# Eight graphs side by side at each state node, and the first LSTM's gates as three float32r products

**Profile.** The page is one execution under the profiler, slowest core; times in us unless marked ns, Lnnn a source line. Parts: engine busy times, 40 slices in busy tenths (PEclk is TensorE's granted clock), DMA queues, the critical chain, the costliest instruction groups (busy, mean ns, idle before and its releaser), DMA issues.

```text
span 837.5 us, 15410 instructions
## 1 busy us (share of the span) xinstructions
PE 805.8 (96%) x4872; PEld 517.8 (62%) x4872; DVE 704.6 (84%) x1795; ACT 593.3 (71%) x1186; POOL 68.9 (8%) x58
## 2 busy tenths in 40 slices
PE   8999999999999999999999999999999977999984
PEld 7667677567757765776567657765675653333542
DVE  5678989888988898898889888998989986677995
ACT  4777777767776677767776777677776762990498
POOL 0000000000000000000000000000000001000674
PEclk9999999999999999999999999999999999999998
DMA  6000010201120012001100110011010110344244
GB/s 214 29 26 2 1 55 22 76 1 36 43 77 0 25 50 75 0 25 50 63 12 25 50 45 31 26 51 51 1 51 2 51 41 36 100 142 133 77 163 188
DMA packets 17691, 44.94 MB, mean 54 GB/s; under 512 B 2032, under 2 KB 3184, under 8 KB 17520
## 3 DMA queue, kind: packets, MB, share of 16 engines
q1 hardware_dynamic: 17648, 44.39, 14.9%
HBM read 27.61 MB, written 16.78 MB: 53 GB/s over the span
## 4 chain that ended last, share of the span: by engine, by line
PE 77%; issue 9%; DVE 9%; ACT 3%; SPq 1%; POOL 0%; DMA 0%; ACTq 0%; DVEq 0%; POOLq 0%
PE gate_bank L812 15%; PE gate_bank L813 15%; PE gate_bank L797 9%; PE gate_bank L828 6%; PE gate_bank L838 6%; PE back_bank L770 3%; PE front_bank L735 3%; PE front_bank L741 3%; PE front_bank L729 3%; PE front_bank L724 3%; DVE bn L1022 3%; PE gate_bank L821 3%; ACT z L940 2%; PE back_bank L778 1%; PE back_bank L780 1%
## 5 line engine op out<-in xcount | busy, mean ns | idle before, releaser
L812 PE MATMUL gate_bank<-h_hi,w_hi 128*128 128x256 f16 (+2 forms) x528 | 165.2, 313 | 5.1 <-DVE h_lo L1115 4.8
L813 PE MATMUL gate_bank<-h_hi,w_lo 128*128 128x256 f16 (+2 forms) x528 | 164.6, 312 | 0.0
L890 ACT ACTIVATE gate_i<-gate_bank,lstm_bias 128x256 f32<-128x256 f32 (+2 forms) x176 | 99.9, 572 | 71.1 <-PE gate_bank L838 58.7
L890 ACT ACTIVATE gate_o<-gate_bank,lstm_bias 128x512 f32<-128x512 f32 (+2 forms) x176 | 99.7, 571 | 35.5 <-PE gate_bank L838 21.1
L828 PE MATMUL gate_bank<-h_lo,w_hi 128*128 128x256 f16 (+2 forms) x384 | 117.7, 306 | 0.0
L1099 DVE SCALAR_TENSOR_TENSOR gate_f<-gate_o,gate_f 128x512 f32<-128x512 f32 (+2 forms) x176 | 95.1, 540 | 23.7 <-ACT gate_f L896 22.9
L812 PE MATMUL gate_bank<-s_hi,w_hi 128*128 128x256 f16 (+2 forms) x384 | 112.5, 301 | 0.5 <-DVE s_hi L1112 0.5
L813 PE MATMUL gate_bank<-s_hi,w_lo 128*128 128x256 f16 (+2 forms) x384 | 112.4, 301 | 0.0
L890 ACT ACTIVATE gate_g<-gate_bank,lstm_bias 128x256 f32<-128x256 f32 (+2 forms) x176 | 100.2, 569 | 6.3 <-PE gate_bank L838 3.3
L838 PE MATMUL gate_bank<-s_lo,w_hi 128*128 128x256 f16 (+2 forms) x384 | 102.4, 302 | 0.0
L896 ACT ACTIVATE gate_f<-cell 128x512 f32<-128x512 f32 (+2 forms) x176 | 88.8, 510 | 16.2 <-DVE cell L1090 9.8
(11 more groups left out here) (162 smaller groups left out, 1573.3 us busy)
## 6 DMA issues: line engine op xcount, KB each, us to landing
x_front<-in_x SPq DMA_DIRECT2D x16, 512.0 KB, 4.4
rows_sb<-in_x SPq DMA_DIRECT2D x16, 512.0 KB, 3.3
x_kept<-normed_sb SPq DMA_DIRECT2D x16, 512.0 KB, 2.7
z<-x_kept SPq DMA_DIRECT2D x16, 512.0 KB, 3.6
out<-z SPq DMA_DIRECT2D x15, 512.0 KB, 3.1
z<-in_wr SPq DMA_DIRECT2D x1, 1536.0 KB, 6.5
out<-z SPq DMA_DIRECT2D x2, 256.0 KB, 2.2
wih_sb<-in_wih SPq DMA_DIRECT2D x1, 192.0 KB, 2.4
```

Source lines behind the costliest of these rows:

```text
L812: mm(dst, w[0], v[0], start=start, stop=False)
L813: mm(dst, w[1], v[0], start=False, stop=False)
L890: ins = activation(acts[gate][h][:, 0:n], gate_bank[h][bank_of(job, gate)][:, 0:n], ACT.Tanh if gate == "g" else ACT.Sigmoid, bias=lstm_bi ...
```

**Starting point.**

| | us |
|---|---|
| median of 3 runs | 840.4 (840.08 to 840.74) |
| the profiled execution | 839.27 |
| its span in the trace | 837.5 |
| TensorE (PE) busy | 805.8 (96%) |
| TensorE weight loads (PEld) busy | 517.8 (62%) |
| VectorE (DVE) busy | 704.6 (84%) |
| ScalarE (ACT) busy | 593.3 (71%) |
| PE's share of the chain that ended last | 77% |

**Reference program.**

```python
h = relu(einsum('ts,bsh->bth', adj, x @ Wg0 + bg0))
h = relu(einsum('ts,bsh->bth', adj, h @ Wg1 + bg1))
for p in range(1, 5):
    nw = T // p
    wins = h[:, :nw * p, :].reshape(B * nw, p, H)
    last = lstm_last(Wih[p - 1], Whh[p - 1], bih[p - 1], bhh[p - 1], wins)   # gates i, f, g, o; zero start
    h = h.at[:, arange(nw) * p + (p - 1), :].set(last.reshape(B, nw, H))
x = layernorm(x + h)
# second network: mix by A_hat, linear 128 -> 256, batch norm, relu, linear 256 -> 128, batch norm
x = layernorm(x + second(x, adj))
```

**Patch.** The state of a half is laid out as [feature, node, 8], so that eight graphs stand side by side at each node. The first LSTM's input h1 and its weights are split into a rounded float32r part and a remainder; each gate becomes three float32r products (high x high, low x high, high x low). h1's remainder is a new VectorE operation ("low") behind each mix1, which reads PSUM; it shares its memory with h0T, so lin0's bias addition now waits for the previous half's first LSTM. The splits of the recurrent weights, one LSTM at a time, are spread over the first half's LSTMs. The warm-up products are 8 of 512 float16 columns in place of 24 of 200 float32r columns. Some scratch tiles of the last stage share memory with a gate tile, and the planner's offsets are set anew (left out here).

```diff
-        wih1_sb = sb("wih1_sb", [P, 3, P])
+        wih1_hi = sb("wih1_hi", [P, 3, P], F32R)
+        wih1_lo = sb("wih1_lo", [P, 3, P], F32R)
...
+        h0T_at = nc.sbuf_base
         h0T = sb("h0T", [P, 2, BANK])
-        h1T = sb("h1T", [P, 2, BANK])
+        h1_lo = nc.alloc_sbuf_tensor_at("h1_lo", [P, 2, BANK], F32R, offset=h0T_at)
+        h1_hi = sb("h1_hi", [P, 2, BANK], F32R)
...
-        h_hi = two("h_hi", [P, 2, P, 4], F16)
-        h_lo = two("h_lo", [P, 2, P, 4], F16)
+        h_hi = two("h_hi", [P, P, GB], F16)
+        h_lo = two("h_lo", [P, P, GB], F16)
...
-            return t[:, :, k:k + p * (nw - 1) + 1:p, :]
+            return t[:, k:k + p * (nw - 1) + 1:p, :]
...
-            pe.wait_ge(sem_zeros, 2)
-            for _ in range(3 * WARM_UP):
-                mm(gate_bank[0][0][:, 0:200], zeros[:, 0:P], zeros[:], start=True, stop=True)
+            pe.wait_ge(sem_zeros, 1)
+            keep_warm(gate_bank[0][0], WARM_UP)
...
-                        mm(to, h_hi[h][:, n, :, b], ident16[:], start=True, stop=False)
-                        ins = mm(to, h_lo[h][:, n, :, b], ident16[:], start=False, stop=True)
+                        mm(to, h_hi[h][:, :, 4 * n + b], ident16[:], start=True, stop=False)
+                        ins = mm(to, h_lo[h][:, :, 4 * n + b], ident16[:], start=False, stop=True)
...
-                    signal(mm(to[:], wih1_sb[:, GATES_FIRST.index(gate), :], h1T[:, k, :], start=True, stop=True),
-                           op, h)
+                    w = [t[:, GATES_FIRST.index(gate), :] for t in (wih1_hi, wih1_lo)]
+                    mm(to[:], w[0], h1_hi[:, k, :], start=True, stop=False)
+                    mm(to[:], w[1], h1_hi[:, k, :], start=False, stop=False)
+                    signal(mm(to[:], w[0], h1_lo[:, k, :], start=False, stop=True), op, h)
...
+            first_half = {
+                ("lin0", "biased", 1): split_input_weights,
+                ("mix1", "low", 1): scale_ahat,
+                (LSTM_JOBS[0], "new"): lambda: split_weights(0),
+                (LSTM_JOBS[1], "low"): lambda: split_weights(1),
+                (LSTM_JOBS[2], "low"): lambda: split_weights(2),
+                (LSTM_JOBS[3], "low"): prepare_back,
+            }
...
+                elif op[1] == "low":
+                    n = op[2]
+                    wait(dve, ("mix1", "out", n), g, h)
+                    signal(ve.scalar_tensor_tensor(out=h1_lo[:, n, :].rearrange("p (t b) -> p t b", b=4),
+                                                   in0=front_to(g, h, n)[:].rearrange("p (b t) -> p t b", b=4),
+                                                   scalar=0.0, in1=h1_hi[:, n, :].bitcast(F32).rearrange("p (t b) -> p t b", b=4),
+                                                   op0=ALU.max, op1=ALU.subtract), op, h)
...
+                    if stage == "lin0":
+                        wait_earlier(dve, (LSTM_JOBS[n], "gate", "o"), g, h, 1)
...
-                        hi, lo = (t[h][:, k].rearrange("p t b -> p (t b)") for t in (h_hi, h_lo))
+                        hi, lo = (t[h][:, :, 4 * k:4 * k + 4] for t in (h_hi, h_lo))
+                        f = f.rearrange("p (t b) -> p t b", b=4)
```

More of the change, by code:

```diff
@@ L1 @@
+import math
 from contextlib import ExitStack
@@ L9 @@
 F16 = mybir.dt.float16
+F32R = mybir.dt.float32r
 ALU = mybir.AluOpType
@@ L39, in matmul_us @@
     return passes * (columns / 2.4 + 2.5) / 1e3
-def seen_us(columns, passes):
-    return passes * (columns / 2.3 + 2.5) / 1e3
+ROUNDED_US = 0.235
 MIX_US = 2 * matmul_us(2 * P + 7, 1)
@@ L79, in front_stage @@
                        ("ACT", (stage, "out", n), scalar_us(BANK, 0) + (0.04 if stage == "lin0" else 0), after))
-            bank_free = (stage, "biased" if stage == "lin0" else "out", n)
+            if stage == "mix1":
+                ops.append(("DVE", (stage, "low", n), vector_us(BANK), [(stage, "out", n)]))
+            bank_free = (stage, {"lin0": "biased", "mix1": "low"}.get(stage, "out"), n)
     return ops
@@ L104, in lstm_stage @@
             for gate in gates:
-                after = [("mix1", "out", job[2])] if gate == "i" else []
+                after = [("mix1", "low", job[2])] if gate == "i" else []
                 after += [(prev, "act", gate)] if job[2] == 1 else []
-                ops.append(("PE", (job, "gate", gate), WIDE_US, after))
+                ops.append(("PE", (job, "gate", gate), 3 * ROUNDED_US, after))
         elif job[2] == 0:
             for gate in gates:
-                ops.append(("PE", (job, "gate", gate), seen_us(n, 3), [(prev, "low")]))
+                ops.append(("PE", (job, "gate", gate), matmul_us(n, 3), [(prev, "low")]))
         else:
             for gate in "igf":
-                ops.append(("PE", (job, "input", gate), seen_us(n, 3), [(prev, "act", bank_reader(prev, gate))]))
+                ops.append(("PE", (job, "input", gate), matmul_us(n, 3), [(prev, "act", bank_reader(prev, gate))]))
             for gate in "ig":
@@ L118, in lstm_stage @@
             ops.append(("PE", (job, "gate", "f"), matmul_us(n, 3), []))
-            ops.append(("PE", (job, "input", "o"), seen_us(n, 3), [(job, "act", "i")]))
+            ops.append(("PE", (job, "input", "o"), matmul_us(n, 3), [(job, "act", "i")]))
             ops.append(("PE", (job, "gate", "o"), matmul_us(n, 3), []))
         for gate in gates:
-            ops.append(("ACT", (job, "act", gate), scalar_us(n, 1), [(job, "gate", gate)]))
+            after = [(LSTM_JOBS[0], "hidden")] if gate == "o" and job == LSTM_JOBS[1] else []
+            ops.append(("ACT", (job, "act", gate), scalar_us(n, 1), [(job, "gate", gate)] + after))
             if gate == "g":
@@ L141, in back_stage @@
             after = [("back", "residual", 0)] if n and not wide else [(LSTM_JOBS[-1], "low")]
-            ops.append(("PE", ("back", "tokens", n, i), matmul_us(P, 4), after if i == 0 else []))
+            ops.append(("PE", ("back", "tokens", n, i), matmul_us(P + 12, 4), after if i == 0 else []))
         ops.append(("DVE", ("back", "residual", n), vector_us(BANK), [("back", "tokens", n, 1)]))
@@ L178, in signal_of @@
         return "front_product"
+    if what == "low":
+        return "front_low"
     return "front_biased" if what == "biased" or op[0] == "lin1" else "front_out"
@@ L194 @@
 EARLIER = {
-    ("mix0", "product", 0, 0): ((1, ("mix1", "out", 1)), (5, ("back", "z", 3))),
+    ("mix0", "product", 0, 0): ((1, ("mix1", "low", 1)), (5, ("back", "z", 3))),
     ("mix1", "out", 0): ((1, (LSTM_JOBS[0], "gate", "o")),),
     ("mix1", "out", 1): ((1, (LSTM_JOBS[1], "gate", "o")),),
+    ("lin0", "biased", 0): ((1, (LSTM_JOBS[0], "gate", "o")),),
+    ("lin0", "biased", 1): ((1, (LSTM_JOBS[1], "gate", "o")),),
     (LSTM_JOBS[0], "gate", "i"): ((2, (LSTM_JOBS[-1], "act", "o")),),
@@ L219 @@
 AHEAD_OP = {
[L220 to L282, removed]
@@ L283 @@
-    ('PE', 'odd', (('lstm', 4, 3), 'input', 'g')): -0.1,
-    ('DVE', 'back', ('back', 'residual', 0)): -0.25,
-    ('DVE', 'back', ('back', 'stats', 0)): -0.4,
[L286 to L292, removed]
@@ L293 @@
-    ('DVE', 'back', ('back', 'z_stats', 3)): 0.15,
+    ('ACT', 'front', ('mix0', 'out', 0)): -0.95,
+    ('PE', 'front', ('mix0', 'product', 1, 0)): -1.3,
+    ('ACT', 'front', ('mix0', 'out', 1)): -2.0,
+    ('PE', 'front', ('lin0', 'product', 0, 0)): -0.65,
+    ('DVE', 'front', ('lin0', 'biased', 0)): -0.45,
+    ('ACT', 'front', ('lin0', 'out', 0)): -0.9,
+    ('PE', 'front', ('lin0', 'product', 1, 0)): -0.55,
+    ('ACT', 'front', ('lin0', 'out', 1)): -0.6,
+    ('PE', 'front', ('lin1', 'product', 0, 0)): -0.9,
@@ new lines @@
+    ('PE', 'front', ('lin1', 'product', 1, 0)): -1.2,
+    ('DVE', 'front', ('mix1', 'low', 0)): -0.7,
+    ('PE', 'front', ('mix1', 'product', 1, 0)): -0.75,
+    ('ACT', 'front', ('mix1', 'out', 1)): -1.15,
+    ('PE', 'even', (('lstm', 1, 0), 'gate', 'i')): -0.6,
+    ('ACT', 'even', (('lstm', 1, 0), 'tanh')): -0.85,
+    ('PE', 'even', (('lstm', 1, 1), 'gate', 'i')): -0.9,
+    ('ACT', 'even', (('lstm', 1, 1), 'tanh')): -1.1,
+    ('DVE', 'even', (('lstm', 1, 1), 'low')): -0.25,
+    ('PE', 'even', (('lstm', 2, 0), 'gate', 'g')): -1.35,
@@ new lines @@
+    ('ACT', 'even', (('lstm', 2, 0), 'act', 'i')): -0.95,
+    ('ACT', 'even', (('lstm', 2, 0), 'act', 'g')): -1.3,
+    ('DVE', 'even', (('lstm', 2, 0), 'high')): -1.0,
+    ('PE', 'even', (('lstm', 2, 1), 'input', 'f')): -0.3,
+    ('PE', 'even', (('lstm', 2, 1), 'high', 'g')): 0.25,
+    ('PE', 'even', (('lstm', 2, 1), 'gate', 'f')): -1.3,
+    ('PE', 'even', (('lstm', 2, 1), 'gate', 'o')): -1.15,
+    ('ACT', 'even', (('lstm', 2, 1), 'act', 'i')): -0.45,
+    ('DVE', 'even', (('lstm', 2, 1), 'cell')): 0.9,
@@ new lines @@
+    ('PE', 'even', (('lstm', 3, 0), 'gate', 'i')): -0.8,
+    ('ACT', 'even', (('lstm', 3, 0), 'act', 'o')): -0.3,
+    ('PE', 'even', (('lstm', 3, 1), 'input', 'i')): -0.45,
+    ('PE', 'even', (('lstm', 3, 1), 'input', 'g')): -1.05,
```

(137 more changed lines are left out.)

8 lines of the change are left out of this document (3 added, 5 removed).

**Forecast.** TensorE was taken to set the pace between 100 and 640 us. Savings of 1.5 us per half, 23 in 16 halves, less 4 us of waits, with small unsummed items, led to 823 us, range 812 to 834.

**After the run.** The kernel now needs 1.5% less time.

The changed kernel takes 827.4 us (median of 4 runs, 825.89 to 827.63) against 840.57 us before on the same chip: a ratio of 0.9845, 95% interval 0.9831 to 0.9858, which is 13.2 us faster. The profiled executions span 825.7 and 837.5 us.

What follows compares the result with a forecast made beforehand.

Steps and rivals of the forecast that it cites:

- the last LSTM: The LSTM at the kernel's end, which drains alone: claimed to gain little, with no sum given.
- 41.5 us per half: Loop between 100 and 640 us: 156 first-LSTM instructions, twelve per half, counted as 13 halves of this length.
- The float32r gate: First LSTM's gates on TensorE: 0.69 us each instead of 0.86, six gates saving 1.0 us per half.
- The state layout: TensorE products reading h in runs of eight save 0.57 us per half; strided transposes give back about 0.1.
- the two terms: Float32r gates and state layout on TensorE: together 1.5 us saved per half, 23 us in 16 halves.
- Waits eat 4 us: Two new PSUM-reading subtractions add 1.4 us of VectorE per half, busy about 38 of 40; waits cost 4 us.
- The weight splits only move, worth 2 us at most: Splitting of weights: the work is only moved, for an effect of 2 us at most.
- The strongest way to slower: First-LSTM float32r passes cost 0.43 us, six gates 2.6 us more per half, kernel near 874 us; slower overall 0.08.

**Why the prediction was right.**

The forecast was 823 us, 812 to 834, faster; measured were 827.4 us. The direction, the mechanism and the range held. The gain was 13.2 us where 17.4 were forecast. The terms with a number, 23 us less 4, would give 19; for the step from there to 17.4 the forecast names the last LSTM and the weight splits without a sum. Its 41.5 us per half, counted in a window, were a little short: half a trip was 42.3 us.

**Main cause.** TensorE streams for less time in every half. In the loop it has no idle time before or after (90.00 and 89.89 of 90 us busy), so what its queue loses the kernel loses: two halves, one trip of the loop, take 82.40 us in place of 84.64. The float32r gates and the layout each carry their part. With float32 gates put back the changed kernel takes 14.0 us more, with the old layout 7.3 us more, with both 19.2 us more, and then it is 6.2 us slower than the kernel before. So 19.2 us come from TensorE's products, and everything else in the change together takes 6.2 us back. One reservation: the order was set for the changed kernel's products and was kept in these runs, so part of the 19.2 and the 6.2 may be an order that does not fit the products put back. No run separates that.

**The float32r gate (1.0 us per half forecast, 0.87 measured).** The prediction took 0.23 us a pass from one float32r warm-up row and 0.69 us a gate. Both prices were right, though the one for the pass was drawn from a single row of another width: a pass is 0.23 to 0.24 us and a gate 0.70, a float32 gate 0.86. Six gates at these prices would give 0.96 us; that putting the float32 gates back costs 0.87 leaves 0.1 us per half unexplained. The Trainium skill, FP8 and Floating Point Precision, section TensorE Precision Notes, states that true FP32 takes four passes through the array. The trace agrees: the float32 gate's 0.86 us is four times 0.215, and a float16 product of 512 columns has its successor 0.21 to 0.22 us later.

**The state layout (0.57 - 0.1 us per half forecast, 0.46 measured by putting the old layout back).** Right. Products on h fell from 387 to 379 ns at 512 columns and from 277 to 273 at 256, to the price of contiguous ones; the strided transposes rose from 219 to 234 and 225 ns. The Trainium skill, SBUF — State Buffer, in Door 1 (a note on "16-byte cachelines"), says that a step to a new line costs and that eight two-byte elements fill one. The trace agrees: runs of four elements of float16 lengthen the record of 512 columns by 8 to 9 ns here, runs of eight by 1 at most.

**The sum (23 us booked for the two terms, 19.2 measured; 4 us booked against them, 6.2 measured).** Each is off by a few us in the direction that makes the gain smaller. Per half the two terms are 1.35 us in the loop (half of 2.70), not 1.5. The step that was wrong, without spoiling the range, is where the rest of the change costs: the forecast spread it over the halves as waits. From the first to the eleventh back, five trips, the kernel takes 423.45 us before, 425.38 with the old layout and the float32 gates both put back, and 411.88 after. So the products give 13.5 us there and the rest costs 1.9. At the two ends the products give 5.6 us (19.1 of span in all) and the rest costs 5.4 (7.3 of span in all). That the ends cancel is chance; so the measured gain is the loop's, 11.57 of 11.8 us.

**"Waits eat 4 us" was near the right size and named the wrong cause.** I laid it to VectorE being busy 38 of 40 us per half. VectorE did become as busy as that (83.33 of 90 us), but cutting the new subtraction from 512 to 4 columns left the kernel at 826.56 us against 826.4 and the trip at 82.42 us against 82.40. What takes time back instead is found in the loop and in the start.

In the loop it is 0.46 us per two halves, by the run with both parts put back. The new order has three gaps before products of the back. One of them, in TensorE's timeline after:

```profile
319.58 0.27 PE L873 MATMUL gate_bank<-s_hi,w_lo 128*128 128x256 f16 x1
319.69 0.27 PE L897 MATMUL gate_bank<-s_lo,w_hi 128*128 128x256 f16 x1
320.08 0.39 PE L836 MATMUL back_bank<-rows_sb,gw_hi 128*128 128x512 f16 x1
```

The product at 319.69 us has its successor 0.39 us later, where the one before it has 0.11 (319.58 to 319.69). Because records overlap, the busy time hides a gap of this size; it shows only from start to start. The same three gaps stand in the run with both parts put back (0.56 us together by the same reading), and the kernel before has none before a product of the back (it has two of 0.1 us elsewhere, which are gone); so they come with the rest of the change, not with TensorE's products. With the subtraction cut to 4 columns they stand unchanged (0.63 us together, 0.64 in the changed kernel), so it is not their cause. That the order makes them is what is left, not shown.

In the start VectorE holds the chain. Over the first 60 us TensorE was busy 57.71 us before and is busy 53.14 us after (53.98 with the old layout and the float32 gates put back); over the first 100 us it was 97.71, 92.75 and 93.63. So with both put back TensorE is busy for 4.1 us less there than before; 1.0 us of this is the shorter warm-up, 3.6 us in place of 4.6. By this estimate the rest of the change costs some 3 us in the start, of the 5.4 at the two ends; where the remaining 2.4 go was not found. The chain of waits runs there through the weight splits, now between the first LSTM's steps, and the new subtraction:

```profile
26.82 0.61 DVE w_hi L1056
27.46 1.29 DVE w_lo L1059 x2
28.75 0.61 DVE mixed L1102
29.41 1.16 PE back_bank L797 x8
```

TensorE waits 2.5 us for h0T and 2.0 us for mixed (what lin0 and lin1 hand on) in the first 100 us. How this divides between the subtraction, the splits and the wait of lin0 for the previous half's first LSTM was not separated.

Near the end TensorE's clock fell, in the profiled execution of the changed kernel. Windows of 4 us after:

```profile
656.00:660.00 4.00, 1.63 (x11) 0.70 (x8) 3.31 (x10) 2.43 (x5) 0.00 (x0) 0.94 0.00 0
660.00:664.00 4.00, 3.41 (x17) 2.42 (x18) 2.80 (x14) 1.73 (x4) 0.82 (x1) 0.50 0.00 0
664.00:668.00 4.00, 4.00 (x27) 3.09 (x26) 3.11 (x9) 1.81 (x5) 0.81 (x1) 0.70 0.00 0
```

TensorE idles 2.89 us until the last half's third LSTM has written its state, and is then granted half its clock: 256-column products start 0.21 us apart in place of 0.11 until 666.3 us, 5.7 us long. Before, the same idle time was followed by 3.4 us of this (674.2 to 677.6). By half of the difference, an estimate from these rows, that is about 1.1 us. It is no price of the change: with both parts put back and with the subtraction cut, the same wait (2.87 and 2.88 us) was followed by full clock (1.00). So the clock is none of the 7.3 us by which the profiled execution with both parts put back is longer than the one before, and why it falls in some executions stays open.

**"The weight splits only move, worth 2 us at most" was too low.** With the splits put back into one block, as before, the changed kernel took 5.6 us more. The forecast looked at the kernel before, where TensorE could run the first LSTM beside the block. In the changed kernel that LSTM needs a VectorE result of its own, which would stand behind the block, and TensorE idled 6.66 us when it did.

**The strongest way to slower** (a float32r pass at the float32 instruction's 0.43 us, 874 us) did not come: a pass is 0.23 us.

**What to carry to other kernels.**

Where one engine is busy without a gap in a loop, price each shape by its time from start to start, sum the savings per trip, and expect them in the loop: here 2.24 us per trip made 11.57 us in five trips, and the spans differ by 11.8. Book the start and the unwinding by themselves, since work that is added to another engine or moved on it can hold the chain there while it is free in the loop (the two ends lost 5.4 us here, and it was chance that the products gave 5.6 there). An order planned for one list of operations is not to be kept for another: with the planner's old offsets the same work took 898 us in place of 827.

**What was not expected of the hardware.**

A float32r product of 512 columns takes 0.23 us from start to start where a float16 one takes 0.22. The 0.33 us shown for the first of a row are no price: the product before it shows 0.10 us less. TensorE ran at half its clock (1.2 of 2.4 GHz: 0.43 us a pass in place of 0.23, granted clock 0.50) after 6.66 us without work at the start of the run with the splits in one block, and after 2.89 us without work near the end of the changed kernel. It was back at 0.23 us a pass from 27.12 us on, and at 0.11 us per 256 columns from 666.3 us on. The length of the wait alone does not settle it: after 2.87 us without work at the same place the kernel with the old layout and the float32 gates put back kept a granted clock of 1.00.
